# A graph network of four layers on one core: first block reordered, 128-row scatter, earlier loads, staged stores

### What is the reference?

```python
edge_index = jnp.stack([src, dst])
h = jnp.maximum(_layernorm(x), 0.0)
x = x + attention(h, src, dst)        # Q[src].K[dst], softmax over 4 heads, segment_sum by dst, @ Wo
h = jnp.maximum(_layernorm(x), 0.0)
x = x + cheb_twice(h, edge_index)     # two ChebConv, K=3: four products with the normalized adjacency
h = jnp.maximum(_layernorm(x), 0.0)
x = x + mlp_layer(h, edge_attr_64, edge_index)
        # message = relu(h[dst] + edge_attr); segment_sum(message, src); Linear, norm, relu, Linear
h = jnp.maximum(_layernorm(x), 0.0)
x = x + gat(h, src, dst)              # leaky_relu scores, softmax over the edges of a dst, weighted sum
```

### What does the change do?

- `front`: counts and products are interleaved from chunk 3 on, not from chunk 9; `past1` is built in two buffers and no longer overlaps the products' tile; the zero-fill of `sorted` is issued before the weights' products; most of the scan over the ranks is done before the last four chunks; the edge table lies in DRAM by partition and is stored as 125 rows of 16,000 bytes (before, 12,500 pieces of 160).
- The scatter takes 128 rows; rows 125 to 127 are zeros, with places of their own in a spare region behind `sorted`.
- The first chunk's rows, node numbers and places are loaded at the end of `attend`, into tiles that `attend` and `spread` share.
- `attend` fills A with zeros on three engines, not two; `junk` is bf16.
- `spread` stores the counts a fifth at a time, each once the one before has landed, between the groups.

```diff
+SPARE = (P - TP) * C2 * TC
...
-            for n in range(IN):
-                v.tensor_scalar(past1[0:G + 1, n * IQ:(n + 1) * IQ, :], ramp1[0:G + 1, :].rearrange("p (c i) -> p c i", c=IQ), endq[0:G + 1, n:n + 1],
-                                None, ALU.is_ge).then_inc(q["past1"], 1)
-                pick(3 + n)
-            v.wait_ge(q["count1"], 2)
...
+            def pick_with(c):
+
+                b = c - 3
                 if 2 <= b < NB + 2:
                     rem(b - 2)
                 pick(c)
                 if 2 <= b < NB + 2:
                     low(b - 2)
-                if b == 4:
+
+            for n in range(IN):
+                v.tensor_scalar(past1[0:G + 1, n % 2, :, :], ramp1[0:G + 1, :].rearrange("p (c i) -> p c i", c=IQ), endq[0:G + 1, n:n + 1],
+                                None, ALU.is_ge).then_inc(q["past1"], 1)
+                pick_with(3 + n)
+            v.wait_ge(q["count1"], 2)
+            own.step(v.tensor_copy(tot1, S.bank[7][:, 0:IC * 3].rearrange("p (c k) -> p c k", k=3)))
+            v.sem_inc(q["count1"], 1)
+            own.did(v.tensor_scalar(item1[:, :, 0], tot1[:, :, 0], -1.0, float(G - 1), ALU.add, ALU.min))
...
+            def places(part, first):
+
+                own.did(v.tensor_scalar(over_[:, part], rank[:, part], float(CAP), None, ALU.is_ge))
+                own.did(v.scalar_tensor_tensor(main[:, part], rank[:, part], float(NB), t1[:, part], ALU.mult, ALU.add))
+                own.settle()
+                own.step(v.tensor_tensor_scan(xa[:, part], over_[:, part], xb[:, part], first, ALU.add, ALU.add))
+
+            EARLY = C2 - 4
+            for c in range(3 + IN, C2):
+                pick_with(c)
+                if c == 13:
                     reaches()
-                if b == 8:
+                if c == 17:
                     firsts()
-                if b == 12:
+                if c == 21:
                     items2()
-            assert C2 - FIRST >= NB + 2
-
-
+                if c == EARLY - 2:
+                    own.did(v.memset(xb, 0.0))
+                if c == EARLY - 1:
...
+            places(slice(EARLY * TC, K), xa[:, EARLY * TC - 1:EARLY * TC])
...
+            for c in range(0, LATE, 5):
+                clear(c, c + 5)
...
-            act.dma_start(S.edges.rearrange("g p k t -> p g (k t)"), edges[0:TP].rearrange("p g k t -> p g (k t)")).then_inc(q["stored"], 16)
+            act.dma_start(S.edges.rearrange("p g k t -> p (g k t)"), edges[0:TP].rearrange("p g k t -> p (g k t)")).then_inc(q["stored"], 16)
...
-                if b == 6:
+
+            for n in range(IN):
+                pe.wait_ge(q["past1"], n + 1)
+                for c in range(n * IQ, (n + 1) * IQ):
+                    mm = pe.matmul(S.bank[7][:, 3 * c:3 * c + 3], past1[0:G + 1, n % 2, c - n * IQ, :], j3[0:G + 1, 0:3], start=True, stop=True,
+                                   skip_group_check=True)
+                if n == IN - 1:
+                    mm.then_inc(q["count1"], 1)
+                count(4 + n)
+                product(n)
+            for c in range(4 + IN, C2 + 1):
+                b = c - 4
+                if c < C2:
+                    count(c)
+                product(b)
...
+def bring_half(I, S, sp, c, hf):
+
+    part = slice(hf * HALF, (hf + 1) * HALF)
+    by_edge = "(p t) f -> p t f"
+    sp.dma_start(S.load[0:TP, hf, :, 0:D], I["edge_attr_64"][bass.ds(c * CE, CE), :].rearrange(by_edge, t=TC)[:, part, :]
+                 ).then_inc(S.landed[hf], 16)
+    with S.nc.allow_non_contiguous_dma(reason="two node numbers behind each row of features"):
+        sp.dma_start(S.load[0:TP, hf, :, D:ROW], S.pairs[bass.ds(c * CE, CE), :].rearrange(by_edge, t=TC)[:, part, :]
+                     ).then_inc(S.landed[hf], 16)
+    sp.dma_start(S.to[:, hf, :], S.pos[:, bass.ds(c * TC + hf * HALF, HALF)]).then_inc(S.landed[hf], 16)
 
...
+            sp.wait_ge(q["zeros"], 5)
+            for hf in range(2):
+                bring_half(I, S, sp, 0, hf)
...
+            g.memset(S.load[:, :, :, :], 0.0).then_inc(q["zeros"], 1)
...
-            g.memset(S.Apad[:, half:2 * half].bitcast(F32), 0.0).then_inc(q["zero"], 1)
+            g.memset(S.Apad[:, third2:2 * half].bitcast(F32), 0.0).then_inc(q["zero"], 1)
...
-            v.memset(S.Apad[:, 0:half].bitcast(F32), 0.0).then_inc(q["zero"], 1)
+            v.memset(S.Apad[:, 0:third1].bitcast(F32), 0.0).then_inc(q["zero"], 1)
...
+            nc.scalar.activation(S.Apad[:, third1:third2].bitcast(F32), blank[:, 0:1].to_broadcast([P, (third2 - third1) // 2]), ACT.Copy
+                                 ).then_inc(q["zero"], 1)
...
-                        g.indirect_dma_start(out=S.sorted, out_offset=bass.IndirectOffsetOnAxis(ap=to[0:TP, hf, t:t + 1], axis=0),
-                                             in_=load[0:TP, hf, t, :], in_offset=None).then_inc(qr[f"sc{hf}"], 16)
+                        g.indirect_dma_start(out=S.sorted, out_offset=bass.IndirectOffsetOnAxis(ap=to[:, hf, t:t + 1], axis=0),
+                                             in_=load[:, hf, t, :], in_offset=None).then_inc(qr[f"sc{hf}"], 16)
...
+            def keep(k):
+
                 act.dma_start(S.counts[k * KR:(k + 1) * KR].rearrange("b k p n -> p b k n"), counts[:, k * KR:(k + 1) * KR]).then_inc(kept[k], 16)
+
+            keep(0)
             for n, (i, j, c) in enumerate(groups):
+                if j == 0 and i in STAGE:
+                    k = STAGE.index(i)
+                    act.wait_ge(kept[k], 16)
+                    keep(k + 1)
...
-        S.edges = dram("edge_table", [G, TP, 5, T])
+        S.edges = dram("edge_table", [TP, G, 5, T])
```

More of the change, by code:

```diff
@@ L154, in front @@
     tilerows = "p (c e) -> p c e"
-    X, Hn, tmp = (take(NB * D).rearrange(blocks, b=NB) for _ in range(3))
+    Hn = take(NB * D).rearrange(blocks, b=NB)
+    here = at[0]
+    past1 = take(2 * IQ * P, BF16).rearrange("p (s c i) -> p s c i", s=2, c=IQ)
+    end_of_past, at[0] = at[0], here
+    X, tmp = (take(NB * D).rearrange(blocks, b=NB) for _ in range(2))
     st = take(4 * NB).rearrange("p (s b) -> p s b", s=4)
+    at[0] = max(at[0], end_of_past)
     here = at[0]
@@ L171, in front @@
     HT = take(KQ * P).rearrange("p (q c) -> p q c", q=KQ)
-    here = at[0]
     R3 = take(NB * SP3 * H * D, BF16).rearrange("p (b s c) -> p b s c", b=NB, s=SP3)
-    end_of_r, at[0] = at[0], here
-    past1 = take(IC * P, BF16).rearrange("p (c i) -> p c i", c=IC)
-    at[0] = max(at[0], end_of_r)
     rest = take(KQ * H * D).rearrange("p (r c) -> p r c", r=KQ)
@@ L216, in front @@
     pairs = sb("f_pairs", [TP, K, 2], F32)[:, :, :]
-    pos = sb("f_pos", [TP, K], I32)[:, :]
+    pos_all = sb("f_pos", [P, K], I32)[:, :]
+    pos = pos_all[0:TP, :]
     q = {n: sem("f_" + n) for n in (
@@ L288, in _ @@
             g.iota(w2, pattern=[[W2, MAXWIN2]], base=W2, channel_multiplier=0).then_inc(q["constc"], 1)
+            g.iota(pos_all, pattern=[[1, K]], base=SORTED - TP * K, channel_multiplier=K).then_inc(q["constc"], 1)
             own.step(g.affine_select(out=shift, in_=shift, compare_op=ALU.not_equal, fill=1.0, base=-1,
@@ L427, in reaches @@
             def reaches():
-                v.wait_ge(q["constc"], 4)
+                v.wait_ge(q["constc"], 5)
                 v.wait_ge(q["dgrp"], 16)
@@ L466, in items2 @@
                 v.sem_inc(q["items"], 1)
-            FIRST = 3 + IN
-            for c in range(FIRST, C2):
-                b = c - FIRST
+            def pick_with(c):
+                b = c - 3
                 if 2 <= b < NB + 2:
@@ new lines, in _ @@
+            own.did(v.tensor_scalar(item1[:, :, 0], tot1[:, :, 0], -1.0, float(G - 1), ALU.add, ALU.min))
+            own.step(v.scalar_tensor_tensor(b1, tot1[:, :, 1], float(P), tot1[:, :, 2], ALU.mult, ALU.add))
+            own.step(v.tensor_tensor(b1, b1, i1, ALU.add))
+            own.step(v.tensor_scalar(item1[:, :, 1], b1, float(LASTB), None, ALU.min))
+            v.sem_inc(q["items1"], 1)
+            v.wait_ge(q["dst"], 16)
+            own.did(v.tensor_scalar(pairs[:, :, 0], src, 1.0, None, ALU.add))
@@ new lines, in _ @@
+            own.step(v.tensor_scalar(pairs[:, :, 1], dst, 1.0, None, ALU.add))
+            v.sem_inc(q["pairs"], 1)
+            def places(part, first):
[3 more added lines that the diff above has]
+                own.step(v.tensor_tensor_scan(xa[:, part], over_[:, part], xb[:, part], first, ALU.add, ALU.add))
@@ L477, in _ @@
+            EARLY = C2 - 4
+            for c in range(3 + IN, C2):
+                pick_with(c)
+                if c == 13:
                     reaches()
-                if b == 8:
+                if c == 17:
                     firsts()
-                if b == 12:
+                if c == 21:
                     items2()
-            assert C2 - FIRST >= NB + 2
-            own.settle()
-            v.wait_ge(q["constc"], 4)
-            own.did(v.tensor_scalar(over_, rank, float(CAP), None, ALU.is_ge))
@@ L488, in _ @@
```

(69 more changed lines are left out.)

### Where does the old version spend its time?

The page is one execution under the profiler, slowest core; times in us unless marked ns, Lnnn a source line. Parts: engine busy times, 40 slices in busy tenths (PEclk is TensorE's granted clock), DMA queues, the critical chain, the costliest instruction groups (busy, mean ns, idle before and its releaser), DMA issues. The chain is left out here.

```text
span 3146.3 us, 62796 instructions
## 1 busy us (share of the span) xinstructions
PE 2041.6 (65%) x17184; PEld 1454.8 (46%) x17185; DVE 2338.0 (74%) x5088; ACT 1151.3 (37%) x3588; POOL 1830.6 (58%) x1662
## 2 busy tenths in 40 slices
PE   5756666666666666628989889365666565640587
PEld 4544444444444444414667667255555554430222
DVE  7679999999999999729332332488888787469899
ACT  0215666666666666523001001022222232117444
POOL 1027777777777777637877877777787776000000
PEclk8876666666666666659996897577776677555799
DMA  5842222222222222282222222445565643100000
GB/s 82 330 187 52 53 56 54 53 54 56 53 53 57 54 53 54 64 277 55 46 47 45 44 44 45 114 100 140 140 161 132 158 100 86 49 0 0 0 0 10
DMA packets 423783, 248.53 MB, mean 79 GB/s; under 512 B 350232, under 2 KB 378452, under 8 KB 423685
## 3 DMA queue, kind: packets, MB, share of 16 engines
q1 hardware_dynamic: 305300, 88.76, 13.6%
q10 hardware_dynamic: 54137, 105.11, 10.5%
q0 software_dynamic: 64288, 53.89, 9.1%
HBM read 152.03 MB, written 94.74 MB: 78 GB/s over the span
## 5 line engine op out<-in xcount | busy, mean ns | idle before, releaser
L1192 POOL DMA_INDIRECT sorted_edges<-r_load,r_to x800 | 1007.4, 1259 | 319.4 <-issue 259.4
L740 POOL DMA_INDIRECT hsrc<-h,edges x808 | 794.6, 983 | 296.0 <-issue 243.4
L1258 PE MATMUL ps<-R,A 128*128 128x192 bf16 x2500 | 330.7, 259 | 51.5 <-DVEq L1476 45.6
L1258 PEld LDWEIGHTS ps<-R,A 128*128 x2500 | 244.2, 98 | 138.0 <-issue 57.1
L1315 PE MATMUL ps<-R,w_work 128*128 128x64 bf16 x3000 | 161.3, 220 | 200.7 <-DVE R L1561 199.4
L887 ACT ACTIVATE lo<-ramp,edges 125x128 bf16<-125x128 int16 x808 | 246.9, 387 | 37.0 <-DMA edges<-edge_table 37.0
L957 PE MATMUL ps<-rwin,there 120*125 120x256 bf16 x800 | 146.7, 343 | 173.6 <-DVE there L783 173.6
L897 ACT ACTIVATE junk<-prod 125x64 f32<-125x64 f32 x800 | 194.2, 245 | 175.5 <-DVE prod L808 175.5
L808 DVE TENSOR_TENSOR prod<-ps,hsrc 125x1024 f32<-125x1024 f32 x200 | 242.5, 1212 | 18.1 <-DVE at L829 16.4
L1315 PEld LDWEIGHTS ps<-R,w_work 128*128 128x128 bf16 x3000 | 138.4, 115 | 238.9 <-DVE w_work L1558 238.9
L1392 ACT ACTIVATE R<-w_work 128x320 bf16<-128x320 f32 x200 | 93.9, 469 | 392.1 <-DVE w_work L1551 262.4
(11 more groups left out here) (396 smaller groups left out, 4183.3 us busy)
## 6 DMA issues: line engine op xcount, KB each, us to landing
w_work<-sorted_edges ACTq DMA_DIRECT2D x42, 825.0 KB
r_load<-in_edge_attr_dram SPq DMA_DIRECT2D x80, 312.5 KB
dstrow<-dst_rows SPq DMA_DIRECT2D x101, 234.4 KB
sorted_edges<-A ACTq DMA_DIRECT2D x25, 825.0 KB, 6.5
counts<-A ACTq DMA_DIRECT2D x5, 4000.0 KB, 33.7
A<-counts SPq DMA_DIRECT2D x12, 1600.0 KB
hsrc<-h,edges POOLq DMA_INDIRECT x808, 2.5
sorted_edges<-r_load,r_to POOLq DMA_INDIRECT x800
```

The lines of the kernel that those rows point to most:

```text
L740: g.indirect_dma_start(out=hsrc[:, s, t, :], out_offset=None, in_=S.h0[:, :], in_offset=bass.IndirectOffsetOnAxis(ap=edges.bitcast(I32)[:, ...
L1192: g.indirect_dma_start(out=S.sorted, out_offset=bass.IndirectOffsetOnAxis(ap=to[0:TP, hf, t:t + 1], axis=0), in_=load[0:TP, hf, t, :], in_ ...
L1258: mm = pe.matmul(S.bank[m][:, 0:SP3 * D], S.A[:, bass.ds(i * (UN * P) + (j * NP + m * P), P)], parts[:, j, :, :].rearrange("p s f -> p (s ...
```

### How fast was the old version?

| | before |
|---|---|
| time, median of 3 | 3153.5 us |
| profiled execution | 3148.0 us, span 3146.3 us |
| VectorE busy | 2338.0 us (74%) |
| TensorE busy | 2041.6 us (65%) |
| GpSimd busy | 1830.6 us (58%) |
| ScalarE busy | 1151.3 us (37%) |
| `front` | 0 to 217 us |
| `attend` | 217 to 1330 us |
| scatter on GpSimd | 1351.5 to 2658 us |
| first group of A transposed | 1372.6 us |
| third layer's loop begins | 2032 us |

### What was predicted before the run?

It took TensorE to pace the first block and VectorE to bind the third layer's loop at about 17 us an item. Gains of 25 + 3 + 17 + 16 = 61 us gave 3092 us, range 3062 to 3130.

### Faster or slower?

New time over old: 0.9857, so faster.

The kernel after took 3104.8 us (median of 10 runs, 3098.0 to 3109.9); the kernel before 3145.8 us in the same comparison (3142.8 to 3173.9). The ratio is 0.9857, with a 95% interval of 0.9836 to 0.9878: 41 us less, where 61 were forecast. The forecast time of 3092 us looks nearer than it is: it was taken off 3153.5 us, the median of three runs, which lay 7.7 us above this median of ten. The profiled execution after has a span of 3102.2 us, against 3146.3 us.

A forecast was written before the change was run, and what follows sets the result against it.

The forecast's parts named there:

- the turn into the second layer: Start of the second layer's block: early-loaded rows and stores a fifth at a time give back 25 us, net 17.
- the first block: First block, paced by TensorE: long table rows, earlier clears and products, and part of the final scan moved take 25 us off.
- the zeroing of A: Memset of A: sharing it with ScalarE gives about 3 us.
- the end of the first layer: Last window of the first layer: SyncE issuing the first chunk's loads ahead of its loads may cost 8 us.
- The scatter: Scatter on GpSimd: 128 rows at the gather's rate save about 220 us there; only the loop's 16 us end wait pays.
- the term for staged stores: Turn: stores a fifth at a time, counted with loaded rows as 25 us; five at about 13 us each set the pace.
- the part of the final scan that was moved ahead: First block: 4 us of the final scan moved forward, counted within the 25 us.
- If the scatter keeps its rate: Scatter no faster: the kernel ends with only the first block's 28 us, at 3125 us.
- The strongest case for slower: Scatter chain: each 0.1 us longer, 80 us setting the end, less 28, 3205 us; slower by over 1% had chance 0.05.

### Why was the forecast right in direction and its gain half too large?

**Main cause.** The gain of 41 us is mostly the loop's end wait for the scatter and the turn into the second layer; it fell short of 61 because staging the stores and moving the zero-fill ahead cost what the forecast left out. The change gains in four places and loses in one. By the marks of the two traces, of 44.1 us in the spans (41 in the medians) the third layer's loop gives 19.7, the turn into the second layer's block 15.8, the first block 13.7 and the zeroing of A 4.2; the end of the first layer takes back 8.6, and 0.6 more goes in the products. Of the 17 us missing from the forecast 61, the first block accounts for 11 and the turn for 9; the loop and the zeroing (forecast at 16 and 3) came out some 4 and 1 better. The rows of a scatter and the staged stores both act on the scatter's end, so their worth depends on each other. With the other parts of the change kept:

| | stores staged | stores at once |
|---|---|---|
| 128 rows | 3104.8 us (as changed) | 3090.9 us |
| 125 rows | 3117.3 us | 3131.2 us |

Staging the stores of the counts (a fifth at a time, each once the one before has landed) gains 14 us where the scatter sets the loop's end and costs 12 to 14 us where it doesn't. The change made it unnecessary with its own other part.

**The scatter: right in mechanism, and near in size.** It was forecast that 128 rows at the gather's rate save some 220 us on GpSimd, of which only the loop's wait of 16 us reaches the end. GpSimd's scatters took 179 us less (1007.4 to 828.1 us busy; 1.04 us each in the mean, not the gather's 0.98), the loop's wait of 16.3 us is gone, and the loop is 19.7 us shorter. With the 128-row scatter alone, on the kernel before, the time fell 19.5 us; with 125 rows put back in the kernel after, it rose to 3117.3 us and the wait of 16.3 us was there again. Some 3 us of the loop's gain stay unassigned. They are within what the loop varies by: in the kernels of these experiments that never waited for the scatter it took 631.4 to 635.6 us.

What makes 125 rows dear is not how many they are: with 112 rows a scatter took 0.942 us, with 128 0.969, with 125 1.187, and only with 125 did each take 16 packets more. That fits a cost of not dividing by 16, but three sizes don't prove that number. The Trainium skill, in "DMA: Bandwidth & Descriptors", section "Why a DMA increments its semaphore by 16 and not by 1", says that a DMA is spread over the largest number of engines up to 16 that divides the outermost dimension of both its source and its destination, which is 16 for 112 and 128 rows and 5 for 125; it also names exceptions for some direct copies issued from GpSimd. The traces agree in so far as the two sizes that 16 divides are the cheap ones. The page has no price for the difference on GpSimd, and no run here shows which engines took part.

**The end of the first layer: right.** A loss of 8 us was forecast from SyncE issuing the first chunk's loads ahead of the last window's. It was 8.6 us. The six issues took 14.7 us of queue time, the last window's gathers waited 8.8 us, and with the same loads put behind the last window's the kernel took 3093.3 us, 10 us less. That and the stores at once were not run together.

**The turn into the second layer: 15.8 us where 25 were forecast.** The step that failed is the term for staged stores. They were counted with the early loads as one gain, with only a remark that the stores at 13 us each set the pace. They are opposed. The early loads let the first store of counts begin at 1321.2 us, right at the block's start; before, it began 26.6 us after it (1330.2 to 1356.9 us). Staging then makes each store wait until the one before has landed (14.6 us each, median), and TensorE reaches the rows faster than that: VectorE waits three times, 9.5, 10.5 and 10.7 us. With the stores issued at once and nothing else changed, the turn took 83.1 us, not 98.9, against 114.7 before, and the kernel took 3090.9 us. Without the staging the turn is thus 31.6 us shorter than before, nearly all of it by the early loads (their part alone was not run; with the 128-row scatter alone the turn was already 3.7 us shorter), and staging gives half of it back. What staging does for others is to keep SyncE's queue moving: with the stores at once one load of x took 24.6 us to issue there, not 5.4, and the first scatter, which waits for a store behind it, started at 1379.4 us, not 1351.6. With 128 rows nobody waits for that.

**The first block: 13.7 us where 25 were forecast.** TensorE's wait of 15.9 us for ScalarE went, and the part of the final scan that was moved ahead gave 4.2 us as counted (from the last pick to the first copy behind the product that follows the scan it was 6.9 us and is 2.6). But the last pick came only 6.4 us earlier (199.8 to 193.4 us), not 20. The forecast put the wait of 15.9 us down to the store that took 39 us to issue behind the edge table's small pieces. That store was out at 77.5 us. The wait ran from 79.3 to 95.2 us, and what held ScalarE's queue in that time was the zero-fill and the store behind it:

```profile
77.57 6.65 ACTq L511 DMA_DIRECT2D sorted_edges<-A  x3
84.26 10.57 ACTq L539 DMA_DIRECT2D items<-A  x1
94.86 0.42 ACT L546 COPY A<-ps 64x128 f32<-64x128 f32 x2 [61.75 <-issue]
```

So the zero-fill already had its price, and moving it ahead moved the price. The forecast named it only as part of the reordering and gave it no cost. Now its 12.4 MB are issued from 28 us on (the DMA engines are full from 40 to 60 us, share 1.01), the store of h behind it took 11.0 us to issue and that of the edge table 20.9, and ScalarE's copies, for which TensorE waits, come after them.

TensorE ranks the edges in 40 counts, and their starts show the balance. The third starts 5.6 us late (45.7 us, not 40.1), behind the zero-fill, and the eleventh 8.4 us late (84.4, not 76.1), since products now stand between the counts. The thirteenth, behind the old wait and the slow count that followed it, starts 9.8 us early (92.0, not 101.8). So the wait and the slow count did give 18 us, of which 8.4 had been spent ahead of them. From there TensorE waits for VectorE 4.5, 2.0 and 2.1 us (at 109.9, 143.4 and 189.4 us), where it had waited 3.1 and 0.6 us for ScalarE, and the last count starts 6.4 us early. The last of these waits comes while VectorE does the part of the scan that was moved ahead, so about half of the 4.2 us were paid there.

Issuing the zero-fill from SyncE's queue won back those early microseconds, but the table's store then took 31.6 us to issue, TensorE waited 6.5 us later on, and the time stayed (3107.7 us). So it is not the queue that holds up the large store behind the zero-fill; the amount in flight fits, though the table's new layout was not tried by itself. Nor was the order of VectorE's work varied. Against all this, 3.1 us more came from something not forecast, the store of the places in 128 rows, which ended the block 2.6 us after the last work, not 5.7.

**If the scatter keeps its rate.** It was forecast that at the old rate the kernel would end at 3125 us, by the gain of the first block and the zeroing (28 us) alone. With 125 rows put back it was 3117.3 us. By the ratio that is 31 us where 28 were forecast, and the nearness is luck: the forecast let the scatter start earlier by the first block's gain, and it started at 1355.0 us, not earlier than the 1351.5 us of before. From the two traces one could think the opposite: the scatter starts at the same moment in the kernels before and after, 1351.5 and 1351.6 us, so that at the old rate nothing could be won. That is wrong too. Before, the second chunk's loads stood behind the five stores of counts, and the scatter waited 42.4 us for them; staged, with 125 rows, it waits 17.9 us. That 24 us, not an earlier start, is what lets its end move from 2658 to 2633 us.

**The strongest case for slower** did not occur: it was that three more rows and writes to spare places make a scatter 0.1 us longer. Each became 0.22 us shorter in the mean (1.26 to 1.04 us).

### What carries over to other kernels?

A shorter chain on an engine that others wait for only at the end is worth just that wait, so read how long it is before you count instructions; here 179 us on GpSimd gave 20. When two parts of a change relieve the same chain, test each with the other in place: staging the stores was worth 14 us with the slow scatter and cost about as much with the fast one. When a wait goes away, ask what stood in the queue during it: a large transfer that is moved ahead takes its price along. Before moving such a transfer or a group of loads ahead, look at what stands behind it, in its queue and on the full DMA engines, and put loads for the next block behind the last ones that this block needs.

### What did the runs show of the hardware that was not expected?

- An indirect DMA of 125 rows of 264 bytes costs GpSimd more (1.187 us in the median, 48 packets) than one of 128 (0.969 us, 32 packets), and 112 rows cost almost what 128 do (0.942 us). The packets of one are worked out from the queue's totals: 51,488 over 1609 indirect DMAs is 32, and the 12,800 more are 16 for each of 800.
- How long a DMA takes to issue can depend on what other DMAs have in flight, on its own queue or on another: the store of the edge table took 2.2 us before the change, in 12,500 pieces (the store behind it then took 39.0), and as 125 rows 20.9 us behind the zero-fill on its own queue, and 31.6 us with the zero-fill on the other queue. A load of x on SyncE's queue took 2.4 us to issue before the change, 5.4 us beside one store of counts, and 24.6 us beside all five on ScalarE's queue.
